# The routed stage in four unequal parts, with a ring of eight loads and the shared expert between the parts

## The chip, the cores and the metric

The kernel runs on one core of one Trainium2 chip. The metric is device time in microseconds for one execution. Times of the kernel before: 719.25 us, the median of three runs (718.53 to 720.66).

## The reference, cut to what matters

The program is one transformer-like block on a tensor of 4 batches x 1024 tokens x 128 features, in float32. Its first half is a Nystrom attention with a graph term; it ends in `alpha`, a softmax over 1024 tokens, and in `enc` and `value`, from which a gated mix is made. The second half is a mixture of experts:

```python
x = x + layernorm(attn(layernorm(x)))          # ends in the gated mix of enc and alpha * value
x = x + layernorm(ffn(layernorm(x)))
# ffn, on 4096 tokens:
logits = x_flat @ gate_w.T                     # 8 experts
top_w, sel = top_k(softmax(logits), 2)         # weights normalised to sum 1
h = gelu(einsum('th,ehf->tef', x_flat, W1) + b1)
y = einsum('tef,efh->teh', h, W2) + b2
out = einsum('teh,te->th', y, combine)
out = out + gelu(x_flat @ sW1 + sb1) @ sW2 + sb2     # the shared expert
```

W1 of an expert is 128 x 512, W2 512 x 128. A kernel computes only the two chosen experts of each token.

## The kernel before, in words

Each engine (SP for DMA queues, POOL, ACT, DVE, PE) has its instructions in an order written out by hand; semaphores join them. The change is in the second half alone, from the moment when `alpha` is there. (In the first half some semaphores are shared between stages so that more are free; instructions and order there are the same.)

A *token tile* is 128 tokens, a *chunk* four of them (CH = 4), a batch eight (TB = 8). The stage is worked off in four parts of one batch each. For a part, these steps make its routing:

- DVE and ACT: `weigh` (alpha times value, less X), `gate` (tanh and square on ACT), `mix`, `mix_moments`, `mix_root` (a Newton root of 13 small DVE instructions over eight tiles), `mix_norm` (ACT), `x1_moments` (adds the skip and takes moments), `x1_root`, `x2_norm`. A chunk is the unit except for the two roots, which are taken for the eight tiles at once.
- PE and ACT: `x2_transposes`, `x2T_copy`, `logits`. DVE: `rank` and `choose` (the two best experts by MAX8 and index search). PE: `ranks` counts by matmul. DVE: `locate` (the row of each token in a list sorted by expert, `pos_i`, and the expert of each list tile, `tile_i`) and `combine`. PE and ACT: `misc` and `misc_copy` (bias of each list tile, combine weights).
- POOL: `send` scatters the normalised tokens to DRAM (`sorted`) by 16 indirect DMAs; after the tiles `fetch` gathers from `result` by 16 more.
- The shared expert: `shared_up`, `shared_gelu`, `shared_down`, `shared_copy`, per chunk.

The list of a part is padded for each expert to whole tiles: NTL = 23 list tiles of 128 rows. For list tile n, SP loads its rows `xs` (64 KB, L411) and its expert's W1 `w1t` (256 KB, L414, by an expert number that L413 reads) into slot n % 4; PE transposes (`tile_transpose`, L1604), DVE copies (`xsT_copy`, L1149), PE does the up-projection (`tile_up`, L1611, eight passes), ACT the gelu (L702), PE the down-projection of tile n - 2 (`tile_down`, L1620, eight passes), DVE copies it out (`y_copy`, L1154) and SP stores it (L421). On SP the store of tile n - 5 stands behind the loads of tile n; a load waits until the up-projection four tiles back has freed its slot.

The order of parts: `head(0)`, `head(1)` (all steps of two batches, one after the other, with their shared expert), then the tiles of part 0; beside them, at fixed tiles j, the preparing and routing of batch 2 (`beside_tiles`); then a joint with the shared expert of batch 2, in which no tile is in work; the tiles of part 1 with batch 3's preparing and the end work of batch 0 (`gather_sum`, `last_norm`, `last_add`, `out_store`); a joint with shared of batch 3; parts 2 and 3 with the end work of batches 1 and 2; and the end work of batch 3 last. Since DVE works in order, what `beside_tiles` puts on it at tile j stands ahead of the `xsT_copy` of tile j + 2.

## Time and profile before

| | |
|---|---|
| median of three runs | 719.25 us (718.53 to 720.66) |
| profiled execution, own time | 715.48 us |
| its span in the profile | 713.7 us |
| PE busy (matmul) | 473.8 us, 66% |
| DVE busy | 345.1 us, 48% |
| ACT busy | 236.1 us, 33% |
| POOL busy | 237.8 us, 33% |
| DMA moved | 64.98 MB, 91 GB/s over the span |

Busy time counts instructions in execution, not waits. The chain that ended last is followed back from the last instruction to what released each one; its shares say which engine the end waited for. A line such as L1611 is a line of the kernel's source. "PEclk" in a table of windows is the share of its full clock (2.4 GHz) that TensorE was granted; "DMA share" the mean busy share of the core's 16 DMA engines.

### The profile page before, as it was taken

How to read it: one execution, taken by the hardware profiler on the slowest of the kernel's cores; microseconds unless marked ns; L12 is line 12 of the kernel's file. 1: busy time of each engine (PE TensorE's matmuls, PEld its weight loads, DVE VectorE, ACT ScalarE, POOL GpSimd, SP SyncE). 2: the span in 40 equal slices, each digit the busy share in tenths (PEclk: the TensorE clock that was granted, in tenths of full speed). 3: DMA queues.
4: the chain of work that ended last, by engine and by line, in shares of the span. 5: the costliest groups of instructions: out<-in, count | busy, mean ns of one | idle time of the engine just before them, and what ended most of it. 6: DMA issues, size and time to landing. Idle time of an engine off the chain costs nothing.

```text
span 713.7 us, 13297 instructions
## 1 busy us (share of the span) xinstructions
PE 473.8 (66%) x4412; PEld 393.6 (55%) x4412; DVE 345.1 (48%) x1349; ACT 236.1 (33%) x637; POOL 237.8 (33%) x251
## 2 busy tenths in 40 slices
PE   2699998786855010085198798976789877887700
PEld 2477574376855010044167796776777767886700
DVE  4955513238999121844634743267630254224425
ACT  2325332450000000342235654464443444444401
POOL 2000000077778774007127005271053710250062
PEclk9759999957977555569589999999899999998855
DMA  7670000740000000001204555264451754674311
GB/s 217 164 219 1 1 0 1 270 114 2 5 0 0 0 1 0 0 1 48 85 12 116 158 155 166 55 195 125 126 156 50 203 141 133 198 208 127 88 48 48
DMA packets 77716, 64.98 MB, mean 91 GB/s; under 512 B 12117, under 2 KB 62546, under 8 KB 77658
## 3 DMA queue, kind: packets, MB, share of 16 engines
q1 hardware_dynamic: 66266, 53.70, 26.1%
q0 software_dynamic: 7168, 8.45, 4.6%
q10 hardware_dynamic: 4224, 2.10, 1.1%
q8 instruction: 32, 0.52, 0.3%
q14 instruction: 26, 0.21, 0.1%
HBM read 41.66 MB, written 22.55 MB: 90 GB/s over the span
## 4 chain that ended last, share of the span: by engine, by line
PE 39%; DVE 18%; POOL 17%; DMA 11%; issue 8%; SPq 3%; ACT 3%; POOLq 0%; ACTq 0%; DVEq 0%
POOL gathered L475 15%; DMA w1t<-in_L_ffn_W_dram 8%; PE PS L1611 7%; PE PS L1620 6%; PE PS L1595 4%; PE PS L1586 4%; PE PS L1393 2%; PE PS L1345 2%; DVE st L1028 2%; POOL yg L502 2%; DMA scores<-dstage 2%; PE PS L1604 1%; PE PS L1557 1%; DVE sh L1165 1%; SPq L413 1%
## 5 line engine op out<-in xcount | busy, mean ns | idle before, releaser
L475 POOL DMA_INDIRECT gathered<-scores,idx x96 | 107.0, 1114 | 121.1 <-DMA scores<-dstage 92.1
L702 ACT ACTIVATE gT<-PS,biasT 128x128 f32<-128x128 f32 x368 | 104.3, 368 | 102.2 <-PE PS L1611 102.0
L1611 PE MATMUL PS<-xsT,w1t 128*128 128x128 f32 x736 | 106.1, 291 | 30.5 <-DVE xsT L1149 29.7
L490 POOL DMA_INDIRECT sorted<-x,pos_i x64 | 64.1, 1002 | 162.9 <-DVE pos_i L1128 143.5
L1611 PEld LDWEIGHTS PS<-xsT,w1t 128*128 128x128 f32 x736 | 96.1, 204 | 34.1 <-DVE xsT L1149 33.6
L502 POOL DMA_INDIRECT yg<-result,pos_i x64 | 61.2, 956 | 128.4 <-DMA result<-yt 98.1
L1620 PE MATMUL PS<-w,gT 128*128 x736 | 101.1, 284 | 0.0
L1620 PEld LDWEIGHTS PS<-w,gT 128*128 128x128 f32 x736 | 94.0, 201 | 0.0
L1154 DVE COPY yt<-PS 128x128 f32<-128x128 f32 x92 | 26.6, 289 | 103.4 <-PE PS L1620 103.4
L1149 DVE COPY xsT<-PS 128x128 f32<-128x128 f32 x92 | 26.4, 287 | 62.6 <-PE PS L1604 61.6
L1521 PE MATMUL PS<-qkp,oht 128*128 128x32 bf16 x1536 | 40.3, 180 | 19.8 <-DVE oht L964 19.8
L1521 PEld LDWEIGHTS PS<-qkp,oht 128*128 128x128 bf16 x1536 | 39.7, 98 | 20.6 <-issue 20.6
L1604 PE MATMUL PS<-ident,xs 128*128 128x128 f32 x92 | 29.0, 315 | 22.2 <-DMA w1t<-in_L_ffn_W_dram 16.2
L964 DVE TENSOR_SCALAR oht<-bc,iota_col 128x512 bf16 (+1 forms) x128 | 39.9, 386 | 1.1 <-issue 1.1
L1539 PE MATMUL PS<-rhs,onehot 128*128 128x24 bf16 x128 | 3.7, 181 | 51.1 <-DVE rhs L1014 51.1
L1550 PE MATMUL PS<-ident,x 128*128 128x128 f32 x32 | 6.8, 350 | 43.8 <-DVE x L1089 42.2
L1586 PE MATMUL PS<-x2T,w1s 128*128 128x512 f32 x64 | 32.9, 667 | 0.9 <-issue 0.9
L1604 PEld LDWEIGHTS PS<-ident,xs 128*128 128x128 f32 x92 | 13.5, 147 | 34.6 <-DMA w1t<-in_L_ffn_W_dram 27.4
L1595 PEld LDWEIGHTS PS<-w2s,hs 128*128 128x128 f32 x256 | 29.7, 192 | 4.2 <-issue 2.9
L1539 PEld LDWEIGHTS PS<-rhs,onehot 128*128 128x128 bf16 x128 | 3.6, 104 | 51.3 <-issue 36.6
L712 ACT ACTIVATE fin<-sh,shiftf,root 128x128 f32<-128x128 f32 x32 | 13.2, 482 | 54.4 <-DVE shiftf L1172 54.4
L1595 PE MATMUL PS<-w2s,hs 128*128 128x128 f32 x256 | 30.1, 276 | 1.0 <-ACT combT L678 1.0
(272 smaller groups left out, 711.6 us busy)
## 6 DMA issues: line engine op xcount, KB each, us to landing
w1t<-in_L_ffn_W_dram SPq DMA_DIRECT2D x92, 256.0 KB
sorted<-zeros SPq DMA_DIRECT2D x4, 1472.0 KB, 12.7
xs<-sorted SPq DMA_DIRECT2D x92, 64.0 KB
result<-yt SPq DMA_DIRECT2D x92, 64.0 KB
scores<-dstage SPq DMA_DIRECT2D x8, 512.0 KB, 2.6
x<-in_L_attn_dense_dram SPq DMA_DIRECT2D x4, 512.0 KB, 6.7
w<-in_L_ffn_W_dram SPq DMA_DIRECT2D x8, 256.0 KB
out_dram<-fin ACTq DMA_DIRECT2D x8, 256.0 KB, 2.5
```

Source lines behind the costliest of these rows:

```text
L475: pool.indirect_dma_start(gathered[:, j:j + 1], None, table, bass.IndirectOffsetOnAxis(ap=idx[:, j:j + 1], axis=0))\
L490: pool.indirect_dma_start(sorted_dram[p].ap(), bass.IndirectOffsetOnAxis(ap=pos_i[:, p, k, t:t + 1], axis=0), x2[:, p % 2, t, :], None).th ...
L502: pool.indirect_dma_start(yg[:, k, t, :], None, result_dram[p].ap(), bass.IndirectOffsetOnAxis(ap=pos_i[:, p, k, t:t + 1], axis=0))\
L702: i = act.activation(gT[:, n % 3, f, :], PS[:, n % 2, f * P:(f + 1) * P], ACT.Gelu, bias=biasT[:, p, f, j:j + 1])
L964: i = dve.tensor_scalar(oht[:, slot, kind, t:t + 1, :], bc16[:, bass.ds(g, 1), kind, :], iota_col[:, t:t + 1], None, ALU.is_equal)
L1154: dve.tensor_copy(yt[:, n % YS, :], PS[:, 2 + n % 2, 0:P]).then_inc(s["y_copied"], 1)
L1521: m = pe.matmul(PS[:, 4 + 2 * slot + kind, c * QK:(c + 1) * QK], oht[:, slot, kind, t, c * P:(c + 1) * P], qkp[:, part, t, kind, :], start ...
L1586: pe.matmul(PS[:, UB[n % 4], :], w1s[:, f * P:(f + 1) * P], x2T[:, c, :], start=True, stop=True)\
L1595: pe.matmul(PS[:, 2 + c, t * P:(t + 1) * P], hs[:, c, f, t * P:(t + 1) * P], w2s[:, f, :], start=(t == 0 and f == 0), stop=False)
L1604: pe.transpose(PS[:, 4 + n % 2, 0:P], xs[:, n % XS, :], ident[:]).then_inc(s["xsT_in_psum"], 1)
L1611: m = pe.matmul(PS[:, n % 2, f * P:(f + 1) * P], w1t[:, n % XS, f * P:(f + 1) * P], xsT[:, n % 2, :], start=True, stop=True)
L1620: m = pe.matmul(PS[:, 2 + n % 2, 0:P], gT[:, n % 3, f, :], w2[:, bass.ds(e, 1), f, :].rearrange("p a d -> p (a d)"), start=(f == 0), stop= ...
```

## The change

The stage is cut into parts of 1, 3, 3 and 1 chunks (4, 12, 12 and 4 token tiles), in place of four of 2 chunks. Their lists have 15, 31, 31 and 15 tiles. All steps now work by chunk: `centre` is moments and root of the mix for four tiles, `skip` the add, moments and root of the second norm. `weigh` is four fused instructions, and the tanh of `gate` reads `value` itself with half of alpha as its scale. The normalised tokens are written over `X`, their transposes over `xT`.

Ahead of the first tile only chunk 0 is routed and shared, and chunk 1 prepared up to its logits. A table (`beside2`) puts every other step at a tile number. Ranking, placing and bias of part 1 stand at tile T1 - 2, followed there by the shared expert of chunks 1 to 3 and all of chunk 4's preparing; shared chunks 4 to 6 stand at T2 - 2, and 7 at T3 - 2 (T1, T2, T3 are 15, 46, 77). The pipeline of tiles is not drained between parts: the transposes run two tiles ahead through the boundary, and up- and down-projections of tiles and of shared chunks take turns on two PSUM banks each (`up_turn`, `down_turn`). The ring of loads has eight slots (XS), that of results six (YS), gathered chunks have four (YG). SP issues W1 ahead of xs, the first seven W1 of a part before it waits for the sends, and the store of tile n - 12 and older behind the loads of tile n. POOL's order is send(0), send(1), fetch(0), send(2), fetch(1), send(3), fetch(2), fetch(3).

The core of the diff (the rest renames indices from batch and chunk to chunk alone, and merges semaphores):

```diff
-    NTL = (2 * TB * P + E * (P - 1)) // P
-    ROWS = NTL * P
     CH = 4
+    PARTS = (1, 3, 3, 1)
+    NP = len(PARTS)
+    CHUNK0 = [sum(PARTS[:p]) for p in range(NP + 1)]
+    NTILES = [(2 * n * CH * P + E * (P - 1)) // P for n in PARTS]
+    TILE0 = [sum(NTILES[:p]) for p in range(NP + 1)]
+    NTOT = TILE0[NP]
+    TM = CH * max(PARTS)
...
-    XS, YS, LAG = 4, 4, 2
+    XS, YS, YG, LAG = 8, 6, 4, 2
...
+        STEPS = ("weigh", "mix", "centre", "skip", "norm2", "turn", "logits")
+        beside2 = {name: [[] for _ in range(NTOT)] for name in
+                   STEPS + ("rank", "locate", "misc", "shared", "gathered", "added")}
+        def chunk_at(c, steps):
+            for name, n in zip(STEPS, steps):
+                beside2[name][n].append(c)
+        def route_at(p, steps):
+            for name, n in zip(("rank", "locate", "misc"), steps):
+                beside2[name][n].append(p)
+        CHUNK_PART = [p for p in range(NP) for _ in chunks_of(p)]
+        T1, T2, T3 = TILE0[1:NP]
+        chunk_at(2, (0, 1, 2, 4, 5, 6, 7))
+        chunk_at(3, (6, 7, 8, 10, 11, 12, 12))
+        route_at(1, (T1 - 2, T1 - 2, T1 - 2))
+        beside2["shared"][T1 - 2] += [1, 2, 3]
+        chunk_at(4, (T1 - 2,) * 7)
+        chunk_at(5, [T1 + k for k in (0, 1, 2, 4, 5, 6, 7)])
+        chunk_at(6, [T1 + k for k in (6, 7, 8, 10, 11, 12, 13)])
+        route_at(2, [T1 + k for k in (14, 16, 18)])
+        beside2["gathered"][T1 + 19].append(0)
+        beside2["added"][T1 + 21].append(0)
+        beside2["shared"][T2 - 2] += [4, 5, 6]
+        chunk_at(7, [T2 + k for k in (0, 1, 2, 4, 5, 6, 7)])
+        route_at(3, [T2 + k for k in (8, 10, 12)])
+        for k, n in enumerate((13, 18, 23)):
+            beside2["gathered"][T2 + n].append(1 + k)
+            beside2["added"][T2 + n + 2].append(1 + k)
+        beside2["shared"][T3 - 2] += [7]
+        for k, n in enumerate((7, 11)):
+            beside2["gathered"][T3 + n].append(4 + k)
+            beside2["added"][T3 + n + 2].append(4 + k)
...
+        ups, downs = [("hs", f) for f in range(FC)], [("sh", 0)]
+        for n in range(NTOT + LAG):
+            if n < NTOT:
+                ups.append(("tile", n))
+            if n >= LAG:
+                downs.append(("tile", n - LAG))
+            if n < NTOT:
+                for c in beside2["shared"][n]:
+                    ups += [("hs", c * FC + f) for f in range(FC)]
+                    downs.append(("sh", c))
+        up_turn = {u: i for i, u in enumerate(ups)}
+        down_turn = {d: i for i, d in enumerate(downs)}
...
+        def up_bank(kind, n):
+            return up_turn[kind, n] % 2
+        def up_free(eng, kind, n):
+            i = up_turn[kind, n]
+            if i >= 2:
+                before, m = ups[i - 2]
+                eng.wait_ge(s["gelu_done" if before == "tile" else "hs_done"], m + 1)
+        def down_bank(kind, n):
+            return 2 + down_turn[kind, n] % 2
+        def down_free(eng, kind, n):
+            i = down_turn[kind, n]
+            if i >= 2:
+                before, m = downs[i - 2]
+                eng.wait_ge(s["y_copied" if before == "tile" else "sh_copied"], m + 1)
...
-            def load_tile(p, j):
-                n = p * NTL + j
-                if j == 0:
-                    sp.wait_ge(s["pads_stored"], 16 * B)
-                    sp.wait_ge(s["owner_ready"], p + 1)
-                    sp.wait_ge(s[f"sent{p % 2}"], 16 * 2 * TB * (p // 2 + 1))
+            def load_w1(n):
+                after(sp, s["h_in_psum"], n - XS + 1)
+                e = sp.value_load(tile_i[0:1, n:n + 1], min_val=0, max_val=E - 1)
+                sp.dma_start(w1t[:, n % XS, :], W1[bass.ds(e, 1), :, :].rearrange("b d f -> d (b f)"))\
+                    .then_inc(s[f"tile_loaded{n % XS}"], 16)
+            def load_xs(n):
+                p = PART[n]
+                j = n - TILE0[p]
                 after(sp, s["xsT_in_psum"], n - XS + 1)
                 sp.dma_start(xs[:, n % XS, :], sorted_dram[p][j * P:(j + 1) * P, :]).then_inc(s[f"tile_loaded{n % XS}"], 16)
-                after(sp, s["h_in_psum"], n - XS + 1)
-                e = sp.value_load(tile_i[0:1, p, j:j + 1], min_val=0, max_val=E - 1)
-                sp.dma_start(w1t[:, n % XS, :], W1[bass.ds(e, 1), :, :].rearrange("b d f -> d (b f)"))\
-                    .then_inc(s[f"tile_loaded{n % XS}"], 16)
-            def store_tile(n):
-                p, j = divmod(n, NTL)
-                sp.wait_ge(s["y_copied"], n + 1)
-                sp.dma_start(result_dram[p][j * P:(j + 1) * P, :], yt[:, n % YS, :]).then_inc(s[f"y_stored{n % YS}"], 16)
-            for n in range(B * NTL):
-                load_tile(n // NTL, n % NTL)
-                if n >= XS + 1:
-                    store_tile(n - XS - 1)
-            for n in range(B * NTL - XS - 1, B * NTL):
-                store_tile(n)
+            stored = [0]
+            def store_tiles(upto):
+                for n in range(stored[0], upto):
+                    p = PART[n]
+                    j = n - TILE0[p]
+                    sp.wait_ge(s["y_copied"], n + 1)
+                    sp.dma_start(result_dram[p][j * P:(j + 1) * P, :], yt[:, n % YS, :]).then_inc(s[f"y_stored{n % YS}"], 16)
+                stored[0] = max(upto, stored[0])
+            sp.wait_ge(s["pads_stored"], 16 * NP)
+            for p in range(NP):
+                if p == 1:
+                    store_tiles(T1 - 3)
+                sp.wait_ge(s["owner_ready"], p + 1)
+                for n in tiles_in(p)[:XS - 1]:
+                    load_w1(n)
+                    store_tiles(n - XS - 3)
+                sp.wait_ge(s[f"sent{p % 2}"], 16 * 2 * CH * sum(PARTS[p % 2:p + 1:2]))
+                for n in tiles_in(p):
+                    if n >= TILE0[p] + XS - 1:
+                        load_w1(n)
+                    load_xs(n)
+                    store_tiles(n - XS - 3)
+            store_tiles(NTOT)
...
+            def fetch(p):
+                for k in range(YS):
+                    pool.wait_ge(s[f"y_stored{k}"], 16 * len(range(k, TILE0[p + 1], YS)))
+                for c in chunks_of(p):
+                    after(pool, s["yg_used"], c - YG + 1)
+                    for t in range(CH):
+                        for k in range(2):
+                            pool.indirect_dma_start(yg[:, c % YG, k, t, :], None, result_dram[p].ap(),
+                                                    bass.IndirectOffsetOnAxis(ap=pos_i[:, k, c * CH + t:c * CH + t + 1], axis=0))\
+                                .then_inc(s[f"yg_loaded{c % YG}"], 16)
 
             send(0)
-            send(1)
-            for p in range(B):
-                if p + 2 < B:
-                    send(p + 2)
+            for p in range(NP):
+                if p + 1 < NP:
+                    send(p + 1)
                 fetch(p)
...
+            def shared(chunks):
+                for c in chunks:
+                    shared_gelu(c)
+                    if c > chunks[0]:
+                        shared_copy(c - 1)
+                for c in chunks[-1:]:
+                    shared_copy(c)
+            def beside_tiles(n):
+                for p in beside2["rank"][n]:
+                    share(p)
+                for p in beside2["misc"][n]:
+                    misc_copy(p)
+                for c in beside2["weigh"][n]:
+                    gate(c)
+                shared(beside2["shared"][n])
+                for c in beside2["centre"][n]:
+                    mix_norm(c)
+                for c in beside2["turn"][n]:
+                    x2T_copy(c)
+                for c in beside2["gathered"][n]:
+                    last_norm(c)
+                for c in beside2["added"][n]:
+                    out_store(c)
+            gate(0)
+            mix_norm(0)
+            x2T_copy(0)
+            gate(1)
+            shared_gelu(0)
+            share(0)
+            misc_copy(0)
+            shared_copy(0)
+            mix_norm(1)
+            x2T_copy(1)
+            for n in range(NTOT):
+                tile_gelu(n)
+                beside_tiles(n)
+            for c in range(CHUNK0[NP] - 2, CHUNK0[NP]):
+                last_norm(c)
+                out_store(c)
...
+            def centre(c):
+                moments(lambda t: yy[:, c % 2, t, :], mvm, c)
+                rsqrt(0, mvm, c, EPS / 4)
+                dve.scalar_tensor_tensor(shiftm[:, chunk(c)], mvm[:, chunk(c), 0], -1.0, root[:, 0, chunk(c)], ALU.mult, ALU.mult)\
                     .then_inc(s["mix_stats"], 1)
 
-            def x1_moments(p, c):
-                dve.wait_ge(s["mix_normed"], 2 * p + c + 1)
-                ds.done(dve.tensor_tensor(x[:, chunk(p, c), :], yy[:, c * CH:(c + 1) * CH, :], x[:, chunk(p, c), :], ALU.add))
-                moments(lambda t: x[:, p * TB + t, :], mvx, half(c))
-            def x1_root():
-                rsqrt(1, mvx, range(0, TB), EPS)
-            def x2_norm(p, c):
-                if p >= 2:
-                    dve.wait_ge(s[f"sent{p % 2}"], 16 * 2 * TB * (p // 2))
-                for t in half(c):
-                    i = dve.tensor_scalar(x2[:, p % 2, t, :], x[:, p * TB + t, :], mvx[:, t, 0:1], root[:, 1, 1, t:t + 1],
+            def skip(c):
+                dve.wait_ge(s["mix_normed"], c + 1)
+                ds.done(dve.tensor_tensor(x[:, chunk(c), :], yy[:, c % 2], x[:, chunk(c), :], ALU.add))
+                moments(lambda t: x[:, c * CH + t, :], mvx, c)
+                rsqrt(1, mvx, c, EPS)
...
+            def prepare(c):
+                weigh(c)
+                mix(c)
+                centre(c)
+                skip(c)
+                norm2(c)
+            dve.wait_ge(s["alpha_ready"], 2)
             dve.memset(assign[:], 0.0)
-            head(0)
-            head(1)
-            for p in range(B):
-                xsT_copy(p * NTL)
-                for j in range(NTL + LAG):
-                    n = p * NTL + j
-                    if j + 1 < NTL:
-                        xsT_copy(n + 1)
-                    if j >= LAG:
-                        y_copy(n - LAG)
-                    if j < NTL:
-                        beside_tiles(p, j)
-            for c in range(2):
-                gather_sum(B - 1, c)
-            for c in range(2):
-                last_add(B - 1, c)
+            prepare(0)
+            rank(0)
+            locate(0)
+            prepare(1)
+            xsT_copy(0)
+            xsT_copy(1)
+            for n in range(NTOT + LAG):
+                if n >= LAG:
+                    y_copy(n - LAG)
+                if n < NTOT:
+                    beside_tiles(n)
+                if n + 2 < NTOT:
+                    xsT_copy(n + 2)
+            for c in range(CHUNK0[NP] - 2, CHUNK0[NP]):
+                gather_sum(c)
+                last_add(c)
...
+            def beside_tiles(n):
+                for p in beside2["locate"][n]:
+                    ranks(p)
+                for p in beside2["misc"][n]:
+                    misc(p)
+                shared(beside2["shared"][n])
+                for c in beside2["turn"][n]:
+                    x2_transposes(c)
+                for c in beside2["logits"][n]:
+                    logits(c)
+            x2_transposes(0)
+            logits(0)
+            shared_up(0)
+            ranks(0)
+            misc(0)
+            shared_down(0)
+            x2_transposes(1)
+            logits(1)
+            tile_transpose(0)
+            tile_transpose(1)
+            owners = {}
+            for n in range(NTOT + LAG):
+                if n < NTOT:
+                    if n in TILE0:
+                        pe.wait_ge(s["owner_ready"], PART[n] + 1)
+                    owners[n] = pe.value_load(tile_i[0:1, n:n + 1], min_val=0, max_val=E - 1)
+                    tile_up(n)
+                if n >= LAG:
+                    tile_down(n - LAG, owners.pop(n - LAG))
+                if n < NTOT:
+                    beside_tiles(n)
+                if n + 2 < NTOT:
+                    tile_transpose(n + 2)
```

## Rows read from the trace of the kernel before

**Rows 1.** The page: its first line.
```profile
span 713.7 us, 13297 instructions
```

**Rows 2.** The chain that ended last, in order of time: start us, us, what.
```profile
333.64 0.54 ACT sw L652
...
382.66 0.91 PE PS L1611 x8
...
440.81 7.11 PE PS L1586 x16
...
457.51 0.31 PE PS L1604
...
502.86 1.69 PE PS L1557 x16
...
531.06 7.11 PE PS L1586 x16
...
547.75 0.32 PE PS L1604
...
675.25 2.69 PE PS L1620 x24
...
680.66 0.94 POOL yg L502
...
699.81 2.48 DMA yg<-result,pos_i
```

**Rows 3.** Timeline of the head: start us, us, engine, line, operation.
```profile
284.36 0.23 DVE L1024 TENSOR_SCALAR alpha<-small 128x8 f32<-128x8 f32 x1
...
295.45 3.18 ACT L660 ACTIVATE yy<-yy,shiftm,root 128x128 f32<-128x128 f32 x8 [7.39 <-DVE shiftm L1073]
...
303.64 2.14 DVE L1089 TENSOR_SCALAR x<-x,mvx,root 128x128 f32<-128x128 f32 x8
...
312.14 0.22 DVE L1096 COPY logit<-PS 128x64 f32<-128x64 f32 x1 [6.36 <-PE PS L1557]
...
321.76 0.23 DVE L1144 TENSOR_TENSOR comb<-spots 128x64 f32<-128x64 f32 x1
```

**Rows 4.** Timelines of tiles in parts 0, 1 and 3.
```profile
420.98 1.06 PE L1611 MATMUL PS<-xsT,w1t 128*128 128x128 f32 x8
...
422.88 1.06 PE L1611 MATMUL PS<-xsT,w1t 128*128 128x128 f32 x8
...
468.23 0.35 SPq L414 DMA_DIRECT2D w1t<-in_L_ffn_W_dram  x1
...
471.47 0.33 PE L1604 MATMUL PS<-ident,xs 128*128 128x128 f32 x1 [0.34 <-DMA w1t<-in_L_ffn_W_dram]
...
612.98 0.35 SPq L414 DMA_DIRECT2D w1t<-in_L_ffn_W_dram  x1
...
615.08 0.35 SPq L414 DMA_DIRECT2D w1t<-in_L_ffn_W_dram  x1
```

**Rows 5.** Timelines around a root at tile 6 and a gather sum.
```profile
396.53 1.06 PE L1611 MATMUL PS<-xsT,w1t 128*128 128x128 f32 x8
...
399.85 1.16 PE L1611 MATMUL PS<-xsT,w1t 128*128 128x128 f32 x8 [1.13 <-DVE xsT L1149]
...
578.14 1.13 DVE L1161 SCALAR_TENSOR_TENSOR sh<-yg,shares,sh 128x128 f32<-128x128 f32 x4
...
580.49 0.87 DVE L1028 BATCH_NORM_STATS2 st<-sh 128x6 f32<-128x128 f32 x4
...
584.61 1.26 PE L1611 MATMUL PS<-xsT,w1t 128*128 128x128 f32 x8 [3.99 <-DVE xsT L1149]
...
587.59 1.71 PE L1611 MATMUL PS<-xsT,w1t 128*128 128x128 f32 x8
```

**Rows 6.** The waits of 382 to 715 us: us in total, times, longest.
```profile
PE PS L1604 <- DMA w1t<-in_L_ffn_W_dram: 16.2, 32, 1.5
```

**Rows 7.** Windows: stretch, PE, PEld, DVE, ACT, POOL busy, clock, DMA share, GB/s.
```profile
618.00:639.00 21.00, 18.23 (x150) 16.91 (x151) 5.00 (x18) 9.47 (x34) 15.12 (x16) 1.00 0.76 211
```

More of the change, by code:

```diff
@@ new lines, in weigh, with mix @@
+            def weigh(c):
+                for t in range(CH):
+                    a = c * CH + t
+                    i = dve.scalar_tensor_tensor(yy[:, c % 2, t, :], value[:, a * P:(a + 1) * P],
+                                                 alpha[:, a % TB:a % TB + 1], X[:, a, :], ALU.mult, ALU.subtract)
+                ds.mark(i)
+            def mix(c):
+                v = yy[:, c % 2]
+                dve.wait_ge(s["sw_ready"], c + 1)
+                ds.wait()
+                ds.done(dve.tensor_tensor(v, v, sw[:, c % 2], ALU.mult))
+                ds.done(dve.tensor_tensor(v, v, X[:, chunk(c), :], ALU.add))
@@ new lines, in prepare @@
+            def prepare(c):
+                weigh(c)
+                mix(c)
+                centre(c)
+                skip(c)
+                norm2(c)
+            dve.wait_ge(s["alpha_ready"], 2)
+            dve.memset(assign[:], 0.0)
+            prepare(0)
[11 more added lines that the diff above has]
+                    xsT_copy(n + 2)
```

658 lines of the change are left out of this document (272 added, 386 removed).

## The prediction

> **What bounds the kernel now.** I read the page's span first, then the chain of work that ended last in order of time, then timelines of single stretches, then the waits. The profiled execution spans 713.7 us [rows 1]; its own time is 715.48 us, and the median of the three timed runs, 719.25, is 3.8 us above that. The sum is made on the span and carried over unchanged.
>
> Three stretches of the chain matter [rows 2]. *Head*: alpha is ready at 284.6 [rows 3], the first up-projection of a tile starts at 382.66: 98 us in which both first batches are prepared one behind the other. *Tile region*: 382.66 to 677.94, 295.3 us for 92 tiles, with two joints of 16.7 us (440.81 to 457.51, 531.06 to 547.75). *Tail*: 35.8 us, where POOL's 16 gathers stand at 1.28 us each, 680.66 to 699.81. Everything ahead of alpha keeps its instructions; some semaphores are merged there, which I cost at nothing, since order and work stay.
>
> Inside the region a tile costs PE 1.90 us when nothing is late: start to start, 420.98 to 422.88 [rows 4]. With loads in the way it is more: the weight load issued at 468.23 frees the transpose at 471.47, 3.2 us later, and that load stood on SP behind the store of a tile five back, so its latency is not covered. A Vector block also stops PE, since the copy of xsT stands behind it in order. The block of the gather sum begins at 578.14 and the next up-projection waits until 584.61: 6.5 us, in which PE had one tile of 1.90, so 4.5 are lost [rows 5]. The block is 6.1 long; a block of B us loses B less 1.6. The clock is then down: the next up-projection but one takes 1.71 instead of 0.9; with the others until 590 that is 1.6 more. So 6.1 per gather sum. A root alone costs 1.4: 396.53 to 399.85 is 3.3 for one tile, and there the clock stays up.
>
> The region of before, in these terms: 92 tiles x 1.90 = 174.8; six gather sums 36.6; preparing two batches beside tiles 21 (four short blocks of about 1, routing 2.5, PE's own 4 each); joints 33.4; filling and draining four parts 4. That leaves 25.5 for loads. The waits show 16.2 on PE directly, in 32 pieces [rows 6], and an isolated transpose costs 0.2 more each, 6.4: 22.6. The two agree, so the terms hold to some 3 us.
>
> **What it gives.**
> *Head.* For one chunk of four token tiles: 303.64 - 284.6 = 19.0 to the second norm for two chunks, less the other chunk's passes (weigh and mix 2.1, moments 1.3, add and moments 2.0) = 13.7; norm 1.1 (half of 2.14); turning and logits (312.14 - 304.7)/2 = 3.7; ranking and placing 9.9 (312.14 to 321.99; it follows the shared up-projection, so four tiles fewer save nothing) = 28.4 [rows 3]. Bias and shared down for two chunks end at 333.6; for one, about 7.4 = 35.8. Then chunk 1, whose ScalarE normalisation stands behind the copy of shared chunk 0: 1.6 + skip 4.4 + norm 1.1 + turn and logits 3.7 + first transposes 0.9 = 11.7. First up-projection after 48 us: **-50**. Its eight sends (1.3 each) and the loads end four us earlier.
> *Tail.* 8 gathers instead of 16: 8 x 1.28 = **-10**.
> *Loads.* With eight slots, and stores twelve tiles back, the waits of 25.5 go. I leave 0.05 a tile (4.6) for SP and DMA traffic: **-21**. SP needs 2.10 us a tile (612.98 to 615.08, no wait between [rows 4]), more than PE's 1.90, but each Vector block gives it time to run ahead.
> NTILES is 15 + 31 + 31 + 15 = 92: no tile more.
>
> **What it costs.**
> *Shared expert.* Seven chunks beside the tiles instead of four. Up-projections of two take 7.11, the joint less its 0.7 of starting 16.0: 8.0 a chunk, 56 against 33.4: **+23**.
> *Preparing by chunk.* The root, which was one for eight tiles, is now one per four, in the same block as its moments. "centre" is moments and root, 580.49 to 584.3 = 3.8, loses 2.4 (2.2 to 2.6, by the two blocks above); "skip" adds an add and is 4.45, loses 3.0. PE's own is 1.3 (logits 1.69/2, turning 0.45 like four of the up-projection's eight passes). About 6.9 for each of chunks 2, 3, 5, 6, 7: 35. Routing of part 2: a ranking block of about 4.2 (12 tiles in one piece with the index search) loses 2.7, placing 5 loses 3.5, PE's own 2: 9 with some clock. Part 3: 4. Together 48 against 21: **+27**.
> *The joint ahead of part 1*, at tile 13. PE there waits for ranks and then bias, with nothing between: 0.4 + 4.3 + 0.9 + 4.7 = 10.3, and 1.5 of its own. The three shared chunks stand behind that, so they hide nothing of it and start at the low clock (+2). Chunk 4's Vector work runs beside them up to "skip", but ScalarE reaches the normalisation of chunk 4 only behind the last shared copy: 0.6 + 1.6 + 4.4 + 1.1 = 7.7 of idle PE, then turning and logits 2.6, then low clock 1.6: 12. Together **+26**. Sends of part 1 (24 x 1.28 = 31, from the placing on) end about 5 us earlier and are covered by these.
> *Late fetch.* Store of tile 76 is issued behind load 88, which waits for up-projection 80: 4 x 1.9 + 1.8 of SP + 2.6 to POOL = 12 us into part 3; its eighth gather lands at 12 + 7 x 1.25 + 2.5 = 23. The gather sum of chunk 4 stands at tile T3+7, 15 us in: Vector waits **+8** with the xsT copy behind it.
> Filling and draining falls from 4 to 3 with the first clock rise: **-1**.
>
> Sum: -50 - 10 - 21 + 23 + 27 + 26 + 8 - 1 = **+2**: span 716, on the median **721.5 us**. The gains are real and are spent again.
>
> *Taken at nothing.* weigh becomes four fused instructions instead of two wide ones and the tanh of the gate four instead of one, no longer waiting for Vector: both 1.1 to 1.7 a chunk, under the 1.6 that a block may have free; were each 0.5 over, 6 x 0.5 = 3. Shared up-projections now alternate over two PSUM banks instead of four, so each (7.11/8 = 0.89) must outlast the gelu of the one before it; the trace has no such pair with tiles around it, so between nothing and 0.2 each, 28 x 0.2 = 6; nothing is taken, since only the high end needs the rest. SP's wait for the sends of the next part has seven weight loads issued ahead of it; behind it stand the token loads and the stores of the part's last tiles, for which only POOL's fetch waits. On POOL the sends of a part now stand between two fetches: 24 x 1.28 = 31 us each, and only the fetch of part 2 comes late, as worked out above. X takes the place of x2 and xT that of x2T, so x2's wait for the sends goes; it cost nothing visible.
>
> The weight load's 3.2 us from issue to use [rows 4] is what the loads' term rests on. By the Trainium skill (DMA: Bandwidth & Descriptors, Anatomy of one DMA) a DMA of GpSimd's path costs about 2.0 us and its bytes at 436 GB/s, an estimate of 2.6 for 256 KB; two tiles share the loop from store to use, so that would be 0.3 less for each of 32 waits, the loads' term 10 smaller and the sum +12.
>
> **Rivals.**
> 1. *The ring gives more.* In loaded stretches a tile takes about 2.4 (150 matmul instructions at 17 a tile in 21 us [rows 7]); over some 60 undisturbed tiles at 0.5 that is 33, not 21, with the short blocks absorbed by the longer ring's slack. For: loads wait in every part. Against: the ring holds xs, not xsT, which has two buffers in either kernel, and 25.5 is all that is left in the account. Faster, by 10: 709 (703 to 714). It decides if the blocks of centre and skip cost under 1.5 each. 0.28.
> 2. *The clock falls at short blocks too.* Ten blocks of 3 us, 1.6 each if all do, half likely: +8 to +16, 730 to 737. Against: the 3.3 us gap at 396.53 cost no clock. The Trainium skill (TensorE: Matmul & The Clock Gate, What's actually happening) has the throttled state as default, released by activity; the trace agrees at the gather sum. 0.15.
> 3. *DMA or SP bounds.* With POOL's gathers running, the engines are 0.76 busy at 211 GB/s [rows 7]; tiles at 1.90 with POOL would want 257 GB/s, 0.93. POOL now has 112 of its DMAs in the region. If tiles settle at SP's 2.07 instead of 1.95: 92 x 0.12 = +11, 732. The Trainium skill (DMA: Bandwidth & Descriptors, Issuing engines are not separate DMA queues) says that they share the same 16 engines. 0.09.
> Forecast (714 to 728): 0.48.
>
> **Numbers.** The range takes in most of rival 1 and the lower parts of 2 and 3: 705 to 735. 0.3% (2.2 us) is about what a measurement can tell. Faster than 717.1: rival 1 and 0.08 of the forecast, 0.36. Slower than 721.4: rivals 2, 3 and 0.20 of the forecast, 0.44. Same: 0.20.
>
> **What would show it.** First up-projection near 333; a PE gap near 10 us ahead of the shared chunks at tile 13 and one near 8 behind them; almost no PE wait on w1t; up-projections 4.3 to 5.0 apart at each centre and skip; a longer Vector wait on yg at tile 84; last gather ten us nearer to the first. Wrong would make it: centre and skip hidden, the head's start later than 340, or tiles at over 2.1 in quiet stretches.

## The result and the profile after

The changed kernel takes 742.36 us (median of 4 runs, 734.93 to 743.25) beside 719.5 of the kernel before in the same job: ratio 1.029 (95% interval 1.023 to 1.036). It is slower, by 23 us, and outside the range. The profiled execution has 742.3 us of its own and a span of 740.5; the sum had given 716. So 24.5 us of it are to be found.

The page, first line and the clock row of its 40 slices:

```profile
span 740.5 us, 13374 instructions
...
PEclk9559999858787555567987979886999988899775
```

The chain that ended last, in order of time (start us, us, what), answers to [rows 2]:

```profile
335.60 2.09 PE PS L1692 x8
...
383.05 1.65 DVE topi L1199 x13
391.55 1.88 PE PS L1656 x8
394.18 9.66 PE PS L1668 x16
...
416.97 3.77 PE PS L1679 x32
422.41 1.55 ACT yy L765 x4
431.37 1.88 PE PS L1633 x8
433.56 1.71 PE PS L1692 x8
```

Head: the first up-projection starts at 335.60 where before had 382.66, with half_alpha at 285.20 (before 284.36). That is -47, forecast -50. Tail: the last tile is down at 715.2, and 25.3 us follow (before 35.8): -10.5, forecast -10. Between them lie 379.6 us where the forecast's terms give 295.3 + 62 = 357.3: **22 of the 24.5 us missed are in the tile region**.

Windows of it: part 0, the joint with shared chunks 1 to 3, part 1, part 2, part 3 (the columns as in [rows 7]). The two stretches left out are shared chunks 4 to 6 (25.5 us) and 7 (8.3).

```profile
335.60:381.40 45.80, 34.97 (x245) 33.16 (x245) 27.07 (x129) 23.04 (x76) 0.00 (x0) 0.87 0.25 67
381.40:433.50 52.10, 34.29 (x164) 22.40 (x165) 19.28 (x114) 15.03 (x30) 23.30 (x24) 0.80 0.25 76
433.50:532.00 98.50, 77.90 (x576) 75.12 (x575) 50.52 (x256) 44.54 (x151) 31.27 (x32) 0.87 0.49 137
557.80:651.40 93.60, 71.09 (x554) 68.82 (x553) 49.61 (x240) 43.82 (x150) 30.69 (x32) 0.89 0.56 153
660.00:715.30 55.30, 36.57 (x287) 35.90 (x285) 20.71 (x93) 21.47 (x73) 22.87 (x24) 0.81 0.38 108
```

The granted clock is 0.80 to 0.89 in every one. The joint takes 52.1: three shared chunks at 8.0 and 28 beside them, forecast 26. Chunks 4 to 7 take 33.8, forecast 32. The four parts together take 293.2; what the terms leave for them is 357.3 less 50 for the joint and 32 for chunks 4 to 7, 275.3. So some 18 of the 22 us lie **beside the tiles of the parts**.

What TensorE waits for in the region. Before, the row beside [rows 6]:

```profile
PE PS L1611 <- DVE xsT L1149: 29.7, 13, 4.7
```

After, where no row of a load is left:

```profile
PE PS L1692 <- DVE xsT L1245: 69.3, 21, 13.7
```

And the two matmul lines of a tile, all 736 of each (busy us, mean ns of one). Before:

```profile
L1611 PE MATMUL PS<-xsT,w1t 128*128 128x128 f32 x736 | 106.1, 291 | 30.5 <-DVE xsT L1149 29.7 <-ACT gT L702 0.4 <-issue 0.2
L1620 PE MATMUL PS<-w,gT 128*128 x736 | 101.1, 284 | 0.0
```

After:

```profile
L1692 PE MATMUL PS<-xsT,w1t 128*128 128x128 f32 x736 | 116.7, 310 | 71.3 <-DVE xsT L1245 69.3 <-ACT gT L810 0.8 <-issue 0.8
L1700 PE MATMUL PS<-w,gT 128*128 x736 | 108.4, 296 | 0.0
```

The 16.2 us of waits for weights [rows 6] are gone. Waits for the Vector copy of xsT grew by 39.6. The same work keeps PE busy 10.6 + 7.3 = 18 us longer, at a lower clock. Over the whole tile region the granted clock was 0.95 before and 0.87 after (windows, the columns as in [rows 7]). Before:

```profile
382.66:677.94 295.28, 243.09 (x1815) 218.54 (x1813) 132.33 (x608) 141.22 (x446) 83.99 (x86) 0.95 0.51 144
```

After:

```profile
335.60:715.20 379.60, 289.22 (x1990) 256.87 (x1990) 167.71 (x833) 161.18 (x496) 108.13 (x112) 0.87 0.40 113
```

Undisturbed, a tile takes exactly what it took in [rows 4]:

```profile
520.63 1.06 PE L1692 MATMUL PS<-xsT,w1t 128*128 128x128 f32 x8
...
522.53 1.06 PE L1692 MATMUL PS<-xsT,w1t 128*128 128x128 f32 x8
```

The longest wait is the one for the late fetch in part 3 (timeline):

```profile
671.36 0.43 SPq L509 DMA_DIRECT2D result<-yt  x1
...
674.71 0.98 POOL L601 DMA_INDIRECT yg<-result,pos_i  x1 [62.11 <-DMA result<-yt]
...
676.90 1.06 PE L1692 MATMUL PS<-xsT,w1t 128*128 128x128 f32 x8
...
686.01 2.35 DVE L1259 SCALAR_TENSOR_TENSOR sh<-yg,shares,sh 128x128 f32<-128x128 f32 x8 [8.73 <-DMA yg<-result,pos_i]
...
692.70 2.08 PE L1692 MATMUL PS<-xsT,w1t 128*128 128x128 f32 x8 [13.74 <-DVE xsT L1245]
```

Tile 76's store at 671.36 lets POOL begin at 674.71; its gathers land at 686.0; the copy of xsT stands behind the block that follows; the next up-projection is 15.8 us after the last, and starts at the low clock (2.08 instead of 1.06). The forecast had this mechanism, with a Vector wait of 8 (it was 8.73), but priced the term at those 8 alone.

A shorter one, at the centre of chunk 5:

```profile
440.02 0.72 ACT L758 ACTIVATE sw<-sw,eps_sb 128x512 f32<-128x512 f32 x1
...
440.78 0.69 DVE L1167 TENSOR_TENSOR yy<-yy,sw 128x512 f32<-128x512 f32 x1
...
442.57 1.16 PE L1692 MATMUL PS<-xsT,w1t 128*128 128x128 f32 x8
...
446.75 1.16 PE L1692 MATMUL PS<-xsT,w1t 128*128 128x128 f32 x8 [2.01 <-DVE xsT L1245]
```

The gate's last ScalarE pass ends at 440.74, Vector's product follows at once, and the following moments and root hold the next copy: 4.18 us from tile to tile, so this centre costs 2.3, forecast 2.4. Both up-projections take 1.16: no clock is lost here. Behind other waits of this length it is, as behind the root of chunk 6:

```profile
466.01 1.29 PE L1692 MATMUL PS<-xsT,w1t 128*128 128x128 f32 x8 [2.35 <-DVE xsT L1245]
467.09 1.92 PE L1700 MATMUL PS<-w,gT 128*128 x8
468.79 0.42 PE L1686 MATMUL PS<-ident,xs 128*128 128x128 f32 x1
469.01 1.68 PE L1692 MATMUL PS<-xsT,w1t 128*128 128x128 f32 x8
470.53 1.06 PE L1700 MATMUL PS<-w,gT 128*128 x8
```

Sixteen matmuls and a transpose take 3.00 there instead of 1.90, and the next up-projection 1.68 instead of 1.06. Of the 12 waits for xsT of 2.0 to 2.6 us in the changed kernel, 6 are followed by an up-projection of 1.38 to 2.08 at once or one tile on, and 6 are not; the single wait of 3.11 (ahead of 496.44) has the low clock behind it too. Until the clock is up again each of the 6 has cost 1.5 to 1.6 (466.01 to 470.53 is 4.52, where at the full clock the same matmuls take 2.9). Before has no wait for xsT of that length (1.78 is its longest outside the gather sums); its six gather sums have waits of 3.56 to 4.74 and the low clock behind each, as the six of the changed kernel have (4.71 to 13.74).

### The profile page after: what moved, and what is told of

It reads as the page before. It is cut to its first block, busy times and chain, and to the rows that moved or that the text cites. A ratio compares the mean times of both kernels' runs of the same rounds, so it can differ in the third digit from the quotient of the medians.

```text
span 740.5 us, 13374 instructions
## 1 busy us (share of the span) xinstructions
PE 491.4 (66%) x4416; PEld 411.9 (56%) x4416; DVE 358.5 (48%) x1469; ACT 239.9 (32%) x661; POOL 237.2 (32%) x251
## 4 chain that ended last, share of the span: by engine, by line
PE 44%; DVE 22%; POOL 16%; issue 8%; ACT 5%; DMA 3%; SPq 1%; POOLq 0%; DVEq 0%; ACTq 0%
POOL gathered L573 14%; PE PS L1692 10%; PE PS L1700 8%; PE PS L1668 5%; PE PS L1679 4%; DVE sh L1259 2%; DVE st L1131 2%; PE PS L1418 2%; PE PS L1466 2%; POOL yg L601 2%; DVE newton L1147 1%; DVE root L1149 1%; DVE newton L1148 1%; DMA scores<-dstage 1%; PE PS L1633 1%
## 5 line engine op out<-in xcount | busy, mean ns | idle before, releaser
L1692 PE MATMUL PS<-xsT,w1t 128*128 128x128 f32 x736 | 116.7, 310 | 71.3 <-DVE xsT L1245 69.3
L1692 PEld LDWEIGHTS PS<-xsT,w1t 128*128 128x128 f32 x736 | 105.9, 221 | 77.6 <-DVE xsT L1245 75.2
L589 POOL DMA_INDIRECT sorted<-X,pos_i x64 | 63.2, 987 | 149.0 <-DVE pos_i L1226 130.4
L1700 PE MATMUL PS<-w,gT 128*128 x736 | 108.4, 296 | 0.0
L1700 PEld LDWEIGHTS PS<-w,gT 128*128 128x128 f32 x736 | 101.6, 214 | 0.0
L1668 PE MATMUL PS<-xT,w1s 128*128 128x512 f32 x64 | 36.0, 702 | 0.0
L1679 PE MATMUL PS<-w2s,hs 128*128 128x128 f32 x256 | 31.6, 284 | 0.4 <-ACT combT L785 0.4
L1624 PE MATMUL PS<-ident,X 128*128 128x128 f32 x32 | 6.3, 332 | 33.0 <-DVE X L1185 33.0
L1686 PE MATMUL PS<-ident,xs 128*128 128x128 f32 x92 | 27.1, 297 | 0.0
L794 ACT ACTIVATE hs<-PS,colsT 128x512 f32<-128x512 f32 x32 | 22.0, 687 | 11.9 <-PE PS L1668 11.3
```

What stands on the lines that cost most here:

```text
L589: pool.indirect_dma_start(sorted_dram[p].ap(), bass.IndirectOffsetOnAxis(ap=pos_i[:, k, t:t + 1], axis=0), X[:, t, :], None).then_inc(s[f" ...
L1668: pe.matmul(PS[:, up_bank("hs", n), :], w1s[:, f * P:(f + 1) * P], x2T[:, c * CW:(c + 1) * CW], start=True, stop=True)\
L1679: pe.matmul(PS[:, bank, t * P:(t + 1) * P], hs[:, c % 2, f, t * P:(t + 1) * P], w2s[:, f, :], start=(t == 0 and f == 0), stop=False)
L1686: pe.transpose(PS[:, 4 + n % 2, 0:P], xs[:, n % XS, :], ident[:]).then_inc(s["xsT_in_psum"], 1)
L1692: m = pe.matmul(PS[:, up_bank("tile", n), f * P:(f + 1) * P], w1t[:, n % XS, f * P:(f + 1) * P], xsT[:, n % 2, :], start=True, stop=True)
L1700: m = pe.matmul(PS[:, down_bank("tile", n), 0:P], gT[:, n % 3, f, :], w2[:, bass.ds(e, 1), f, :].rearrange("p a d -> p (a d)"), start=(f = ...
```

## The experiments

The theory after the two traces: **the length of the Vector blocks and what stands in order behind them set the time, and many of them take the clock as well.** Rivals: the new ring and stores cost something themselves; the parts of 4, 12, 12, 4 cost what they cost whatever the blocks. Times are medians; every ratio is to the kernel before in the same job. "By the ratios" is the difference of two ratios times 718 us; after's is 1.029, and its interval is 5 us to either side, so a single edit's worth against after is known to some 6 us.

**e1, the late gather later.** Chunk 4's gather sum goes from tile T3+7 to T3+12, chunk 5's behind the last tile (the loops behind the tiles, not shown, take three chunks instead of two).

```
-        for k, n in enumerate((7, 11)):
+        for k, n in enumerate((12,)):
```

> The changed kernel with the gather sum of chunk 4 at tile T3+12 instead of T3+7, and that of chunk 5 behind the last tile. Theory (Vector blocks stop PE, and here the block also waits for POOL's gathers): the stall of 15.8 us between two up-projections in part 3 shrinks to the 6 of a ready gather sum (-9), the second one (5 + 1.8 of low clock) leaves the region (-6), and the tail holds three gather sums beside eight gathers without growing: -14, near 728. Rival (the wait only moves, since the last gathers and the tail follow POOL and not the tiles): 740 or more, with a longer tail.

727.12 us, ratio 1.013 (1.008 to 1.019): 12 less by the ratios, 15 by the medians. The timeline of part 3 then has one gap:

```profile
678.40 1.06 PE L1692 MATMUL PS<-xsT,w1t 128*128 128x128 f32 x8
...
680.30 1.06 PE L1692 MATMUL PS<-xsT,w1t 128*128 128x128 f32 x8
...
687.20 2.08 PE L1692 MATMUL PS<-xsT,w1t 128*128 128x128 f32 x8 [4.95 <-DVE xsT L1245]
```

A gather sum whose data are there loses 5 us and the clock; the late one lost 13.7 and the clock. The two moves together are worth 12 to 15; the part of it that is lateness is 13.7 less 4.9, some 9.

**e2, gather sums in three pieces.** Sum, moments and root stand at three tiles one behind the other, so that copies of xsT come between. The lines below are shortened; ScalarE's `last_norm` and the last add stand one or two tiles later for it.

```
 for c in beside2["gathered"][n]:            gather_sum(c)
+for c in beside2["gathered"][max(n - 1, 0)]: sum_moments(c)
+for c in beside2["gathered"][max(n - 2, 0)]: sum_root(c)
```

> The changed kernel with each gather sum cut into three pieces in three consecutive tiles: the sums (2.3 us), the moments (1.3), the root (2.5). Theory (a block of B us costs B less 1.6, and 1.6 more by the clock when it is long): each gather sum costs about 1.6 instead of 6.1, for six of them -27; the one of chunk 4 still waits for its gathers, so about -22, near 720, and the clock behind the blocks stays up. Rival (DVE's total work beside the tiles, or DMA traffic, sets the pace and not the length of a block): within 3 us of the changed kernel. Rival (low clock alone is what is lost and comes from the shared chunks and routing): -5 at most.

716.57 us (10 runs), ratio 0.999 (0.996 to 1.002): 22 less by the ratios. PE's waits for xsT fall from 69.3 to 47.7, and its two matmul lines are busy 215.6 us instead of 225.1: waits and clock both come back. One edit of order alone takes back all that the change had lost.

**e3, chunk 4's normalisation ahead of the last shared copies** (ScalarE, inside the shared stretch at the joint).

```
                     shared_gelu(c)
+                    if c == 2:
+                        mix_norm(4)
```

> The changed kernel with ScalarE's normalisation of chunk 4 behind the gelus of shared chunk 2 instead of behind the last shared copy. Theory: Vector's skip and second norm of chunk 4 run beside shared chunk 3, the idle PE of about 9 us between the shared expert and the turning of chunk 4 goes, and its low clock: -9 to -11, unless the sends of part 1 then end last (24 x 1.28 from the placing, about 5 us of margin), which would cut it to -5. Rival (the sends or the loads of part 1 end last anyway): no change.

728.12 us, ratio 1.016 (1.009 to 1.022): 10 less by the ratios. In its timeline the turning follows the shared bias at once, where after has 429.58:

```profile
417.66 1.12 PE L1684 MATMUL PS<-b2big,combT 33*128 33x512 f32 x2
418.72 0.66 PE L1627 MATMUL PS<-ident,X 128*128 128x128 f32 x4
...
421.38 1.13 PE L1695 MATMUL PS<-xsT,w1t 128*128 128x128 f32 x8
```

**e4, two shared up-projections into the gaps** ahead of the ranks and of the bias at the joint; ScalarE's gelus move with them (not shown).

```
+                if n == T1 - 2:
+                    shared_up(1)
                 for p in beside2["locate"][n]:
                     ranks(p)
+                if n == T1 - 2:
+                    shared_up(2)
```

> The changed kernel with the up-projections of shared chunk 1 ahead of PE's ranks of part 1 and those of chunk 2 ahead of its bias matmuls, ScalarE in the same order. Theory: they fill 7 to 8 of the 10 us in which PE waits for ranking and placing: -7 to -9 (734). Rival (placing and with it POOL's sends are what the start of part 1 waits for): -2 or less, because the gain is given back as a wait for the sends.

733.32 us, ratio 1.019 (1.014 to 1.025): 7 less by the ratios, 9 by the medians; its interval and after's overlap a little. But PE's two waits in the gaps, 4.4 and 5.0, become 0.8 and 1.2, as much as is gained. e3 and e4 show the two halves of the joint's term apart.

**e5, all four** (chunk 4's gather sum at T3+11).

> The changed kernel with all four edits: gather sums in three pieces, that of chunk 4 at tile T3+11 and that of chunk 5 behind the last tile, chunk 4's normalisation behind the gelus of shared chunk 2, and the up-projections of shared chunks 1 and 2 ahead of ranks and bias. Theory: 742 less 26 for the pieces, less 8 for what is left of chunk 4's wait, less 13 at the joint (not 14 + 9: the sends of part 1, 31 us from the placing, then end last): 695. Rival (the gains are independent and add up): 678. Rival (all four removed the same low clock once): 712 or more.

699.92 us, ratio 0.974 (0.968 to 0.980). The four alone add up to 50 by the ratios, together they give 40. Two overlaps are seen: the gather sums that e1 moves are among those that e2 splits, and at the joint, with PE's two gaps filled, the first tokens of part 1 now come last. PE waits for them once, behind POOL's sends, as the expectation had said:

```profile
PE PS L1703 <- DMA xs<-sorted: 5.7, 1, 5.7
```

**e6, the split in the kernel before.** The same three pieces (the second chunk's root three tiles on instead of one), nothing of the change.

> The kernel before, with its gather sums in three pieces in three tiles, nothing else. Theory (the length of a block is what costs, in either kernel): six blocks of 6.1 fall to about 1.6, less what the loads take back since the ring of four no longer catches up during the blocks (some 5): 719 - 27 + 5 = 697. Rival (the blocks cost nothing beyond the loads' waits, since the ring catches up behind them): 715 or more.

696.97 us, ratio 0.973 (0.967 to 0.979): 19 less. Its waits:

```profile
PE PS L1614 <- DMA w1t<-in_L_ffn_W_dram: 20.9, 41, 1.8
PE PS L1621 <- DVE xsT L1149: 5.3, 10, 1.4
PE PS L1630 <- ACT gT L702: 7.7, 3, 2.9
```

Vector's 29.7 became 5.3, and the waits for loads rose from 16.2 in 32 pieces to 20.9 in 41; three waits for ScalarE's gelu, 7.7 us in all, are new. The price of long blocks is none of the change's doing; and a load that is late behind a long block is in part hidden by it. The change itself costs 21 us with long gather sums (after against before) and 19 with short ones (e2 against e6). So the gather sums, six in either kernel, are not what makes the changed kernel slower than before; that is left to its own blocks, its joint, its shared chunks and the one late fetch.

**e7, a ring of four in the changed kernel** (`XS` from 8 to 4, stores then eight tiles back, memory as for eight).

> The changed kernel with a ring of 4 loads instead of 8 (stores then stand eight tiles back, the first three weights of a part are issued early). Theory: the deeper ring gave about 21 us, part of which the store order gives, so this is +10 to +20 on the changed kernel's 742. Rival (ring worth more, as 2.4 against 1.9 us a tile over most of 92): +30 or more. Rival (the Vector blocks hide the loads in this kernel, so the ring gives nothing): within 3.

739.53 us, ratio 1.034 (1.027 to 1.041), against 1.029: no change that the intervals show. PE waits for its loads 0.6 us in all, never for weights. The ring that was to give the largest part of 21 us gives nothing here. This expectation failed.

**e8, moments and roots at tiles of their own** for chunks 5, 6 and 7, with a tile more between gate and mix. To make room the routing of parts 2 and 3 and the gather sums of chunks 0 to 3 move one to five tiles later (only chunk 5's line is shown).

```
-        chunk_at(5, [T1 + k for k in (0, 1, 2, 4, 5, 6, 7)])
+        chunk_at(5, [T1 + k for k in (0, 2, 3, 4, 6, 7, 8, 9, 10)])
```

> The changed kernel with moments and root of chunks 5, 6 and 7 in tiles of their own, in both norms, and a tile more between gate and mix; later steps move 3 to 5 tiles back to make room. Theory (block length): each of these three chunks loses about 2 us instead of 5.4 + 2 of waiting for the gate and some low clock, so -12 to -18 (727). Rival (only blocks of over 6 us matter, those of 4 are hidden): within 3 us of 742.

726.01 us, ratio 1.014 (1.008 to 1.021): 11 less by the ratios, 16 by the medians, over six blocks. Waits for xsT fall by 8.1, from 69.3 to 61.2. The expectation, 12 to 18 less, holds by the medians and is just missed by the ratios; as other steps moved too, the gain need not be the blocks' length alone.

**e9, all five edits.**

> The four edits and the split moments and roots of chunks 5 to 7 together. Theory: 700 less the 16 that the split roots gave alone, less 2 or 3 that both counted (low clock): 686. Rival (Vector's sum of work beside the tiles is by now the bound): 696 or more.

692.77 us, ratio 0.965 (0.962 to 0.969). Between the two expectations: e8's edit is worth 6 beside the others, for which no run shows the reason. The waits for xsT are 33.5 in 23 pieces, none over 3.2; the 5.7 for the first tokens of part 1 is still there.

**e10, the stores alone in the kernel before**: eight tiles back instead of five, ring of four, six buffers of yt.

```
-                if n >= XS + 1:
-                    store_tile(n - XS - 1)
+                if n >= XS + 4:
+                    store_tile(n - XS - 4)
```

> The kernel before with its ring of four loads, but the store of the tile eight back behind the loads instead of five back (six result slots for that). Theory, formed since a ring of 4 in the changed kernel cost nothing: the loads waited because a store of a recent tile stood in front of them on SP, not because there were four slots; so this alone takes most of the 22 to 25 us of loads: 697 to 703. Rival (four slots are what holds the loads back, and in the changed kernel the long Vector blocks hid it): 714 or more. Rival (SP's own 2.07 us a tile is left): 705 to 710.

713.88 us (10 runs), ratio 0.995 (0.992 to 0.998): 4 less, not the 697 to 703 that was expected; the theory that stores alone held the loads back fell.

```profile
PE PS L1611 <- DVE xsT L1149: 38.2, 18, 5.3
PE PS L1604 <- DMA w1t<-in_L_ffn_W_dram: 9.6, 15, 1.5
```

The waits for loads lost 6.6 and those for Vector gained 8.5.

**e11, e6 and e10 together.**

> The kernel before with both: gather sums in three pieces and stores eight tiles back. Theory: 697 less what the stores give, 15 to 22: 675 to 682, under the changed kernel with all its edits, so that the parts of 4, 12, 12 and 4 would bring nothing of their own. Rival (both remove the same waits): 692 or more.

691.09 us, ratio 0.963 (0.958 to 0.967): 7 beyond e6, half or less of the 15 to 22 expected, and level with e9 of the new parts.

**e12 and e13, a ring of eight in the kernel before** (stores then twelve back), with its long blocks and with e6's short ones.

> Before with stores twelve tiles back and a ring of 8 slots for token tiles and weights; its parts and its Vector blocks stay as they are. In the profile of the version with four slots and stores eight back, TensorE still waited 9.6 us for loads, and its waits for the Vector copy had grown from 29.8 to 38.2 us. Theory 'blocks take back what loads give': the 9.6 go too, the waits for Vector grow by most of it, and the time is 710 to 713 (that of four slots was 713.9). Rival 'four slots hold the loads back': 9.6 us fall out in full, 703 to 705. By the prediction's loads term it would be 698.

> Before with the gather sum in three pieces, stores twelve back and the ring of 8. With four slots it took 691.1 us, and TensorE waited 10.9 us for loads in 21 pieces. Theory 'blocks take back what loads give': with short blocks there is less to take back, so more than half of 10.9 falls out: 681 to 686. Rival 'the number of slots is worth nothing in any kernel': 690 to 692.

e12: 704.88 us, ratio 0.984 (0.980 to 0.989); e13: 682.83 us (681.35 to 685.66), ratio 0.955 (0.951 to 0.960), the fastest of all. The slots are worth 7.5 beside e10 and 5.5 beside e11. PE waits in e12 and then in e13:

```profile
PE PS L1612 <- DVE xsT L1150: 41.0, 18, 6.4
```

```profile
PE PS L1622 <- DVE xsT L1150: 20.8, 20, 3.0
```

In e12 the 16.2 are all gone, and the waits for Vector grew by 11.3, to 41.0. Yet the time fell by 11.3 us, not by 5: the forecast's own 6.4 for isolated transposes beside the 4.9 net of waits would make it up; that sum is argued, not isolated. My theory for e12 (710 to 713) overlooked them. So in before the whole loads term is worth **11, not 21**.

**e14, a ring of four in e9.**

> After with all five edits (692.8 us) and a ring of four instead of eight, stores eight tiles back; the memory is laid out as for eight. Theory 'blocks take back what loads give': with short blocks the four slots now cost something, 697 to 703. Rival 'the number of slots is worth nothing in any kernel': 691 to 694.

694.29 us, ratio 0.968 (0.964 to 0.973) against e9's 0.965: nothing that the intervals show, where 697 to 703 was expected. The slots are worth something in the even parts and nothing in the new ones.

**e15 and e16, the order of a tile's two loads.** The change also issues the weights ahead of the tokens. e15 swaps them in the kernel before, e16 in e10.

```
-                sp.dma_start(xs[:, n % XS, :], ...)
                 sp.dma_start(w1t[:, n % XS, :], ...)
+                sp.dma_start(xs[:, n % XS, :], ...)
```

> Before with one swap: for each tile the 256 KB of weights are issued ahead of the tile's tokens, as after does it. Stores five tiles back and four slots stay. TensorE waited 16.2 us for the weights in 32 pieces, 0.5 each, and the swap issues them by the token load's 0.43 us earlier. Theory 'order of issue': the waits fall to 4 to 8 us, and the time by about 4 to 8 from before, ratio 0.989 to 0.995. Rival 'slots': waits as before, ratio 0.998 to 1.002.

> Before with stores eight tiles back, four slots, and the same swap of the two loads. Without the swap the ratio to before was 0.995, with TensorE waiting 9.6 us for loads in 15 pieces; with eight slots it was 0.984 and no wait. The changed kernel with four slots has no such wait either, and issues the weights first. Theory 'order of issue': the waits fall below 2 us and the ratio to 0.984 to 0.988, as with eight slots. Rival 'slots': 0.993 to 0.996, waits near 9 us.

e15: 717.07 us, ratio 0.999 (0.996 to 1.002). e16: 713.09 us, ratio 0.993 (0.990 to 0.996), as e10. In e16 PE waits for the tokens as long as e10 did for the weights:

```profile
PE PS L1604 <- DMA xs<-sorted: 9.6, 15, 2.0
```

The order is worth nothing; whichever load is issued second is the one waited for. The theory of the order fell. Why four slots suffice in the new parts stays open. A reading that fits, and was not tried by itself: SP takes 2.05 to 2.17 us a tile in stretches without a wait (before, after and e13) against PE's 1.90, so a long run of tiles without a stop eats up the slots, and in the new parts a block or a shared chunk comes every few tiles and lets SP catch up.

## Why the prediction missed, by its own steps

- **Right: the head, the tail, quiet tiles.** -47.1 for -50, -10.5 for -10, 1.90 a tile.
- **Right in mechanism, near in size: the joint ahead of part 1 and the shared chunks.** 28 for 26 and 33.8 for 32. The two gaps stood where they were said to: PE idle, but for the short ranks, from the last tile until the bias at 391.55, and until 429.58 behind the shared chunks. e4 and e3 took 7 and 10 out of them.
- **A term taken at nothing: shared up-projections over two banks.** The prediction put it between nothing and 6 and took nothing. One chunk's eight take 3.88 where before had 7.11 for sixteen, and a shared chunk 8.5 instead of 8.0; that is the 2 us of chunks 4 to 7 (chain):

```profile
532.06 7.55 PE PS L1668 x16
...
544.23 3.88 PE PS L1668 x8
```

- **The term that failed most: loads, -21.** The prediction let the time go with the waits, one for one but for 4.6. The waits did go, to none. But the two kinds of wait stand in for each other: where a load no longer holds PE up, a Vector block does so for longer. e6 shows it from one side (blocks short: loads waited for 4.7 more), e10 and e12 from the other (loads waited for 6.6 and 16.2 less: blocks waited for 8.5 and 11.3 more). In before the full term is 11 (e12). Carried over to the changed kernel, that is 10 us of the miss. The prediction had noted that each Vector block gives SP time to run ahead, and did not turn it round.
- **Mis-sized: late fetch, +8.** The 8 were Vector's wait, 8.73. A gather sum in place costs PE a wait of 4.7 to 4.9, which the account of six sums holds already; the late one cost 13.7, so lateness itself took 9. e1 gets back 12 to 15, as chunk 5's sum leaves the tiles with it.
- **Missed: the clock at short blocks.** This was rival 2, at 0.15, and its mechanism and size are what the trace shows: the clock down at half of the short waits (6 of 12), 1.5 to 1.6 each, 9 to 10 us; the forecast's sum had the clock at gather sums and nothing for it at short blocks. The one gap in before that spoke against it (396.53, [rows 5]) was a wait of 1.13, and stood for gaps twice as long. The two matmul lines are busy 18 us longer in all, the joint and the parts' starts among it. The Trainium skill (TensorE: Matmul & The Clock Gate, What's actually happening) has the throttled state as default, released by activity. The trace agrees at 692.70, where eight matmuls take 2.08 us behind the long gap, the lower of the two levels of 1.2 and 2.4 GHz.
- **Right in size: centre and skip.** 2.3 lost at the centre that was looked at, forecast 2.4; e8, which cuts six such blocks, gives 11.
- **Rival 1 (the ring gives more) and rival 3 (DMA or SP bounds) did not come**: e7 and e12 for the first, the 1.90 of quiet tiles for the third. The DMA share beside tiles is 0.49 and 0.56 in parts 1 and 2; in the stretch below it is 0.76, as in [rows 7], POOL sends beside half of it, and the seven tiles from 518.73 to 530.11 start 1.90 apart:

```profile
518.00:532.00 14.00, 14.00 (x127) 14.00 (x126) 3.42 (x14) 8.44 (x31) 5.57 (x6) 1.00 0.76 196
```

The misses add up: head 3, joint 2, shared chunks 2, loads 10, late fetch 1, the clock 9 to 10, 27 to 28 against 24.5. The sum is not closed more tightly than that, since the loads' 11 were measured in before, and in the changed kernel no run takes the whole term out. None of the three signs that the prediction named as proof against it appeared: centre and skip were not hidden, the head did not start later than 340, quiet tiles did not take over 2.1. They tested its terms one by one, and not what the terms leave each other. So the prediction had the mechanisms and the likelier sign, slower, but two terms were mis-sized, loads and clock, both to the same side.

And the direction: the gains of the head and the tail are real, 57 us. The change pays for them by seven shared chunks in the region instead of four, by preparing beside tiles, and by a joint ahead of part 1. With the blocks short the even parts, e13 at 0.955 of before, beat the new ones, e9 at 0.965.

## What to carry to other kernels

On an engine in order, price a block by its length less what the neighbour has queued (here B less 1.6 us) and cut it before anything is moved: one split of six sums was worth 19 us in one kernel and 22 in the other, as much as the whole restaging had cost. Waits that lie side by side are not added: the time that a removed wait gives back is what is left when the next one in the queue has been subtracted. Blocks of about 4 us, each behind a wait of 2.0 to 2.6, are not cheap either, where half of them take the clock; the pieces of 1.3 to 2.5 us of e6 left waits for xsT of 1.4 at most.

## What the runs showed of the hardware that was not expected

- The same 1472 matmuls of the tiles kept TensorE busy 18 us longer, at a mean granted clock of 0.87 over the tile region instead of 0.95, though nothing about them had changed: only the gaps between them had. Waits for xsT of 2.0 to 2.6 us brought the clock down in 6 cases of 12, the one of 3.1 and all 12 of 3.5 us and more did so each time.
- For SP a tile with three DMAs costs 2.05 to 2.17 us of issue (670.49 to 672.54 in part 3 of after; 2.10 in before, 2.10 to 2.17 in e13), more than TensorE's 1.90. Of a tile's two loads the one issued second is the one that is late: 9.6 us in 15 pieces either way (e10, e16).
